# A recommendation tower on one core: layers set between gram pieces, first ids sent first, and three subtractions moved to GpSimd

### What is the reference?

```python
e = stack([tbl_f[ids[:, f]] for f in range(26)], axis=1)     # 512 x 26 x 128, fp32
v = concatenate([dense[:, None, :], e], axis=1)              # 27 vectors a sample
pairs = einsum('bnd,bmd->bnm', v, v)[:, triu(27, k=1)]       # 351 products
z = concatenate([dense, pairs, dense], axis=1)               # 607
h = relu(z @ W_top1 + b_top1)                                # 512
h = relu(h @ W_top2 + b_top2)                                # 256
y = h @ W_top3                                               # 512 x 1
```

### Which lines change?

The sync engine sends the ids of the first group before the gather indices, and waits for them to land before it issues the other loads. GpSimd makes the low parts of picked tables 6, 8 and 10 (counted in the order of picking), ahead of its gathers number 13, 19 and 25; VectorE makes the other eight. On TensorE the pieces of a quarter's layers stand between pieces of the next quarter's gram, `layer1_dense` is split in two halves, and the turns come earlier in the list. `square` unfolds all three parts before it packs, in the first two quarters; in the last two it keeps the old order. The two banks of `turn_ps` are handed out in the new order (`USERS`).

```diff
+POOL_LOW = {6: 13, 8: 19, 10: 25}
...
+        def wait_low(eng, h):
+
+            n = sum(i <= h for i in POOL_LOW)
+            eng.wait_ge(low_dve, h + 1 - n)
+            if n:
+                eng.wait_ge(low_pool, n)
...
+            load_ids(0)
             sp.dma_start(idx[:], idx_in).then_inc(idx_here, DMA)
-            load_ids(0)
+            sp.wait_ge(ids_in[0], DMA)
             load_ids(1)
             load(1)
...
+            def lower(h):
+                w = slice(0, rows_on[h] * D)
+                pool.wait_ge(high_ready, h + 2)
+                if h >= HIGHS:
+                    pool.wait_ge(onehot_used, slots(GROUP_OF[h - HIGHS] + 1))
+                pool.tensor_tensor(low[:, h % HIGHS, w], tab[:, h % TABS, w],
+                                  high[:, h % HIGHS, w].bitcast(F32), ALU.subtract).then_inc(low_pool, 1)
...
                 for at in range(a, b):
+                    for h in POOL_LOW:
+                        if POOL_LOW[h] == t * NGA + at:
+                            lower(h)
                     f = GATHERED[at]
...
-            layer1_dense(0)
-            gram(0, 0, Q)
-
+            layer1_dense(0, 0)
+            gram(0, 0, 10)
+            layer1_dense(0, 1)
             turn(6)
+            gram(0, 10, 23)
+            turn(7)
+            gram(0, 23, 27)
+            turn(8)
+            gram(0, 27, Q)
+
+
+            turn(9)
+            gram(1, 0, 4)
             turn_pairs(0, 0)
-            turn(7)
+            gram(1, 4, 8)
+            turn_pairs(0, 1)
             layer1_pairs(0, 0, 0)
-            turn_pairs(0, 1)
             layer1_pairs(0, 0, 1)
+            gram(1, 8, 12)
+            turn_pairs(0, 2)
             layer1_pairs(0, 1, 0)
-            turn_pairs(0, 2)
             layer1_pairs(0, 1, 1)
-            turn(8)
+            gram(1, 12, 16)
             layer1_pairs(0, 2, 0)
             layer1_pairs(0, 2, 1)
-            a, b = PARTS[1]
-            gram(1, 0, a)
-            layer1_dense(1)
-            gram(1, a, b)
+            gram(1, 16, 20)
+            turn(10)
+            turn(11)
+            gram(1, 20, 24)
             layer2(0, 0)
-            turn(9)
-            gram(1, b, Q)
+            gram(1, 24, 28)
+            layer1_dense(1, 0)
+            layer1_dense(1, 1)
+            gram(1, 28, Q)
 
             layer2(0, 1)
+            turn(12)
+            gram(2, 0, 4)
             turn_pairs(1, 0)
...
+                if t + 1 < T - 1:
+
+                    for r in range(NR):
+                        unfold(r)
+                    for r in range(NR):
+                        pack(r)
+                else:
+                    for r in range(NR):
+                        unfold(r)
+                        pack(r)
...
                 for h in members(g):
-                    lower(h)
+                    if h not in POOL_LOW:
+                        lower(h)
```

More of the change, by code:

```diff
@@ L52 @@
 COPIER = [A, A, A, A] + [A, V, A, A] + [A, A, A, V] + [A, V, A, V, V]
[L55 to L59, removed]
+POOL_LOW = {6: 13, 8: 19, 10: 25}
+USERS = [0, 1, 2, 3, 4, 5, 6, 7, 8, 9, (0, 0), (0, 1), (0, 2), 10, 11, 12, (1, 0), (1, 1), (1, 2), 13, 14,
+         (2, 0), (2, 1), (2, 2), 15, 16, (3, 0), (3, 1), (3, 2)]
 WARM = 16
@@ L150, in build @@
         high_ready = sem("high_ready")
-        low_ready = sem("low_ready")
+        low_dve = sem("low_dve")
+        low_pool = sem("low_pool")
         vt_hot = sem("vt_hot")
@@ L200, in load @@
                 if h >= TABS:
-                    sp.wait_ge(low_ready, h - TABS + 1)
+                    wait_low(sp, h - TABS)
                 sp.dma_start(tab[:, h % TABS, 0:rows_on[h] * D], tables[PICKED[h]]).then_inc(tab_in[h], DMA)
@@ L271, in pick @@
                         if part == 1:
-                            pe.wait_ge(low_ready, h + 1)
+                            wait_low(pe, h)
                         for k in range(n):
@@ L283, in pick @@
                     pe.wait_ge(high_ready, hs[-1] + 2)
-                    pe.wait_ge(low_ready, hs[-1] + 1)
+                    wait_low(pe, hs[-1])
                     for k in range(n):
@@ L327, in keep_busy, with layer1_dense @@
                     pe.matmul(tail_ps[:, 1].rearrange("p c b -> p (c b)"), warm[:, 0:P], warm[:], start=True, stop=True)
-            def layer1_dense(t):
+            def layer1_dense(t, half):
                 if t == 0:
@@ L334, in layer1_dense @@
                 else:
-                    pe.wait_ge(h1_act, CH * t)
-                    pe.wait_ge(h1_dve, CH * t)
-                for o in range(C1):
+                    pe.wait_ge([h1_act, h1_dve][half], CH * t)
+                for o in range(half * CH, (half + 1) * CH):
                     pe.matmul(h1_ps[:, o // CH, o % CH, :], w1_dense[:, 0, o * P:(o + 1) * P],
@@ L397, in _ @@
             turn(5)
-            layer1_dense(0)
-            gram(0, 0, Q)
+            layer1_dense(0, 0)
+            gram(0, 0, 10)
+            layer1_dense(0, 1)
             turn(6)
+            gram(0, 10, 23)
[5 more added lines that the diff above has]
+            gram(1, 0, 4)
             turn_pairs(0, 0)
-            turn(7)
+            gram(1, 4, 8)
+            turn_pairs(0, 1)
             layer1_pairs(0, 0, 0)
-            turn_pairs(0, 1)
             layer1_pairs(0, 0, 1)
+            gram(1, 8, 12)
+            turn_pairs(0, 2)
             layer1_pairs(0, 1, 0)
-            turn_pairs(0, 2)
             layer1_pairs(0, 1, 1)
-            turn(8)
+            gram(1, 12, 16)
             layer1_pairs(0, 2, 0)
             layer1_pairs(0, 2, 1)
-            a, b = PARTS[1]
-            gram(1, 0, a)
-            layer1_dense(1)
-            gram(1, a, b)
+            gram(1, 16, 20)
+            turn(10)
+            turn(11)
+            gram(1, 20, 24)
             layer2(0, 0)
-            turn(9)
-            gram(1, b, Q)
+            gram(1, 24, 28)
+            layer1_dense(1, 0)
+            layer1_dense(1, 1)
+            gram(1, 28, Q)
             layer2(0, 1)
+            turn(12)
+            gram(2, 0, 4)
             turn_pairs(1, 0)
-            turn(10)
+            gram(2, 4, 8)
+            turn_pairs(1, 1)
             layer1_pairs(1, 0, 0)
             layer1_pairs(1, 0, 1)
-            turn_pairs(1, 1)
             layer3(0)
+            gram(2, 8, 12)
+            turn_pairs(1, 2)
             layer1_pairs(1, 1, 0)
             layer1_pairs(1, 1, 1)
-            turn_pairs(1, 2)
-            turn(11)
+            gram(2, 12, 17)
             layer1_pairs(1, 2, 0)
             layer1_pairs(1, 2, 1)
[L434 to L437, removed]
+            gram(2, 17, 22)
+            turn(13)
+            gram(2, 22, 27)
             layer2(1, 0)
-            gram(2, b, Q)
+            layer1_dense(2, 0)
+            layer1_dense(2, 1)
+            gram(2, 27, Q)
             layer2(1, 1)
+            turn(14)
             turn_pairs(2, 0)
-            turn(12)
             layer1_pairs(2, 0, 0)
@@ L450, in _ @@
             turn_pairs(2, 2)
-            turn(13)
             layer1_pairs(2, 2, 0)
             layer1_pairs(2, 2, 1)
-            turn(14)
+            turn(15)
             layer2(2, 0)
+            turn(16)
             layer2(2, 1)
[L457 to L460, removed]
+            gram(3, 0, 17)
             layer3(2)
-            layer1_dense(3)
-            gram(3, a, Q)
+            layer1_dense(3, 0)
+            layer1_dense(3, 1)
+            gram(3, 17, Q)
             keep_busy(KEEP)
@@ L554, in _ @@
             copy_turned(act, act.copy, 6)
+            copy_turned(act, act.copy, 7)
+            copy_turned(act, act.copy, 8)
+            copy_turned(act, act.copy, 9)
             copy_pairs(0, 0)
-            copy_turned(act, act.copy, 7)
             copy_pairs(0, 1)
             copy_pairs(0, 2)
-            copy_turned(act, act.copy, 8)
             relu1(0)
-            copy_turned(act, act.copy, 9)
+            copy_turned(act, act.copy, 10)
+            relu2(0)
+            copy_turned(act, act.copy, 12)
             copy_pairs(1, 0)
-            relu2(0)
-            copy_turned(act, act.copy, 10)
             copy_pairs(1, 1)
+            copy_y(0)
             copy_pairs(1, 2)
-            copy_y(0)
             relu1(1)
+            relu2(1)
+            copy_turned(act, act.copy, 14)
             copy_pairs(2, 0)
-            relu2(1)
-            copy_turned(act, act.copy, 12)
             copy_pairs(2, 1)
+            copy_y(1)
             copy_pairs(2, 2)
-            copy_y(1)
             relu1(2)
-            copy_turned(act, act.copy, 14)
             relu2(2)
@@ L610, in lower @@
                 dve.tensor_tensor(low[:, h % HIGHS, w], tab[:, h % TABS, w],
-                                  high[:, h % HIGHS, w].bitcast(F32), ALU.subtract).then_inc(low_ready, 1)
+                                  high[:, h % HIGHS, w].bitcast(F32), ALU.subtract).then_inc(low_dve, 1)
             def square(t):
```

(7 more changed lines are left out.)

### What does the profiler show before the change?

One profiled execution on the slowest core, in us unless ns is written; L12 is line 12 of the kernel. 1 busy time (PEld: TensorE's weight loads), 2 busy tenths in 40 slices (PEclk: granted clock), 3 DMA queues, 4 the chain that ended last, 5 costly groups with the idle time before them and its releaser, 6 DMA issues.

```text
span 116.3 us, 3475 instructions
## 1 busy us (share of the span) xinstructions
PE 102.4 (88%) x1516; PEld 81.6 (70%) x1516; DVE 63.2 (54%) x132; ACT 39.1 (34%) x65; POOL 68.5 (59%) x70
## 2 busy tenths in 40 slices
PE   5988989699999999999985899999984999775892
PEld 2434868488888788888864698877873979572880
DVE  0089999999999999995100810081201604208021
ACT  4353394760770940710310540242200424300122
POOL 3378878877777777777677677677677000000000
PEclk9999999999999999999999999999999599999999
DMA  3799887999993111121122212122222100000000
GB/s 79 234 350 362 247 268 258 310 423 397 387 391 110 45 45 48 45 70 48 45 59 59 51 52 66 51 52 61 54 56 62 28 0 0 6 0 6 0 6 0
DMA packets 5543, 14.05 MB, mean 121 GB/s; under 512 B 1620, under 2 KB 2008, under 8 KB 5528
## 3 DMA queue, kind: packets, MB, share of 16 engines
q1 hardware_dynamic: 3320, 9.37, 22.1%
q0 software_dynamic: 1920, 3.94, 12.3%
q10 hardware_dynamic: 288, 0.52, 1.6%
HBM read 13.82 MB, written 0.00 MB: 119 GB/s over the span
## 4 chain that ended last, share of the span: by engine, by line
PE 70%; DVE 14%; issue 8%; DMA 4%; ACT 2%; SPq 0%; DVEq 0%
PE h_ps L290 15%; PE gram_ps L290 14%; PE h_ps L353 11%; PE gram_ps L319 11%; DVE onehot L602 8%; PE tail_ps L366 6%; PE turn_ps L301 5%; DMA ids_all<-in_hot_ids 4%; DVE low L610 3%; PE h_ps L338 3%; PE tail_ps L379 2%; PE turn_ps L346 2%; ACT VT L499 1%; DVE Z L618 1%; PE gram_ps L278 1%
## 5 line engine op out<-in xcount | busy, mean ns | idle before, releaser
L256 POOL DMA_INDIRECT emb<-in_tbl,idx x60 | 67.5, 1125 | 21.0 <-issue 18.0
L602 DVE TENSOR_SCALAR onehot<-ids_all,row 128x1024 fp32r<-128x1024 int16 (+1 forms) x60 | 34.0, 635 | 5.0 <-DMA ids_all<-in_hot_ids 5.0
L290 PE MATMUL h_ps<-onehot,high 128*128 128x512 f32 x44 | 17.3, 393 | 1.1 <-DVE onehot L602 1.1
L618 DVE STREAM_TRANSPOSE Z<-gram_ps 128x192 f32<-128x192 f32 (+1 forms) x12 | 5.6, 465 | 23.4 <-PE gram_ps L319 23.4
L319 PE MATMUL gram_ps<-VT 128*27 128x27 f32 x1024 | 13.0, 193 | 5.7 <-issue 4.3
L290 PE MATMUL gram_ps<-onehot,high 128*128 128x512 f32 x44 | 17.5, 397 | 0.4 <-ACT VT L499 0.4
L290 PE MATMUL gram_ps<-onehot,low 128*128 128x512 f32 x44 | 17.2, 390 | 0.0
L290 PE MATMUL h_ps<-onehot,low 128*128 128x512 f32 x44 | 17.2, 390 | 0.0
L319 PEld LDWEIGHTS gram_ps<-VT 128*27 128x27 f32 x1024 | 10.7, 104 | 8.3 <-issue 6.7
L494 ACT CAST high<-tab 128x1024 fp32r<-128x1024 f32 (+1 forms) x10 | 11.3, 1148 | 15.0 <-PE gram_ps L290 5.6
L353 PE MATMUL h_ps<-ZT,w_pair 128*128 128x128 f32 x96 | 14.6, 295 | 1.4 <-issue 1.4
(11 more groups left out here) (38 smaller groups left out, 78.7 us busy)
## 6 DMA issues: line engine op xcount, KB each, us to landing
tab<-in_tbl SPq DMA_DIRECT2D x6, 512.0 KB, 5.5
tab<-in_tbl SPq DMA_DIRECT2D x4, 640.0 KB, 7.1
ids_all<-in_hot_ids SPq DMA_DIRECT2D x4, 256.0 KB, 5.8
emb<-in_tbl,idx POOLq DMA_INDIRECT x60, 2.7
w_pair<-in_w_pair SPq DMA_DIRECT2D x1, 768.0 KB, 9.6
tab<-in_tbl ACTq DMA_DIRECT2D x2, 256.0 KB, 4.1
w_dense<-in_w_dense SPq DMA_DIRECT2D x1, 512.0 KB, 6.8
w<-in_w SPq DMA_DIRECT2D x1, 512.0 KB, 10.7
```

The source lines that it names most:

```text
L256: pool.indirect_dma_start(emb[:, t % EMBS, at, :], None, tables[f], bass.IndirectOffsetOnAxis(idx[:, t, f:f + 1], 0)).then_inc(gathered[t ...
L290: last = pe.matmul(hot_ps[g % 2][:, j, :], w, onehot[:, (slots(g) + k) % RING, j, :], start=(part == 0 and k == 0), stop=(part == 1 and k ...
L602: dve.tensor_scalar(onehot[:, s % RING, 0:len(GROUPS[g]), :], ids_all[:, fs, :], row[:, at + k:at + k + 1], None, ALU.is_equal).then_inc(o ...
L618: dve.transpose(Z[:, a0 - 1:a1 - 1, :], src[:, a0:a1]).then_inc(z_ready, 1)
```

### How fast was the old version?

| what | before |
|---|---|
| time, median of 3 runs | 118.17 us (117.72 to 118.47) |
| the profiled execution's own time | 118.14 us |
| its span | 116.3 us |
| TensorE busy | 102.4 us, 88% |
| VectorE busy | 63.2 us, 54% |
| GpSimd busy | 68.5 us, 59% |
| ScalarE busy | 39.1 us, 34% |
| gathers, issue to landing | 2.7 us (median of 60) |

### Faster or slower?

Slower: a run takes 4.1% more time than it did.

| what | after |
|---|---|
| time, median of 4 runs | 122.63 us (121.94 to 123.40); before, beside it: 117.94 us |
| ratio to before | 1.041, 95% interval 1.031 to 1.051 |
| the profiled execution's own time | 123.40 us |
| its span | 121.6 us |
| TensorE busy | 105.9 us, 87% |

The change made the kernel 4% slower. Ratios leave out executions more than 1.5% above the fastest of their kernel; medians hold them all. Gathers are counted from 0, in the order of GpSimd's list. The chain of waits of the kernel after answers the earlier trace rows: its shares by engine, then pieces by start us, us, what.

A forecast was written before the change was run, and what follows sets the result against it. TensorE (busy 88%) and GpSimd's sixty gathers were taken to set the end: 81 + 35.6 + 8 - 3 gives a 121.5 us span, 1.9 more as timed, 3 off for a faster GpSimd: 120.5 us, range 114.5 to 123.5.

The forecast's parts named there:

- GpSimd needs 2.3, 2.8 and 2.8 us for the low parts: GpSimd's three low parts (1024, 1280, 1280 columns): estimated at 2.2 ns a column, 7.9 us together, moving later gathers back.
- TensorE stalls about 2 us at the first low part: Picking on TensorE: the first low part stands before a gather started at 30.18 us; picking stalls some 2 us.
- The gather that completes the third quarter lands near 81 us, and 40.6 us of work follow: End of third quarter: landing moves from 73.3 to about 81 us; then 35.6 + 8 - 3 us are left.
- The new order wants that gather near 71 us: TensorE's turn completing the third quarter: the new order wants its last gather near 71 us instead of 80.4.
- The sum, a span of 121.5 us: Whole span: 81 + 35.6 + 8 - 3 gives about 121.5 us, 1.9 more as timed.
- this allowance: Final forecast time: 3 us taken off in case GpSimd is faster than estimated.
- The one-hots start 1.5 us sooner: Front of the kernel: the one-hots' ids, which took 4.92 us to land, may land 1.5 us earlier.
- Spreading the layers removes gaps, about 4 us: TensorE: layers spread between gram pieces may remove gaps such as one of 1.38 us, about 4 us in all.
- The way to the other side: Early gathers run unhindered and hide the low parts; with saved front and gaps, 115 us; chance of faster 0.37.

### Why was the prediction right?

The kernel went from 117.94 to 122.63 us, 4% slower; 120.5 us was predicted, with a range of 114.5 to 123.5. **The main cause: three subtractions put into GpSimd's queue (the low parts of three picked tables) take 8.27 us there, every gather behind them moves back, and the new order of the layers wants those gathers sooner than the old one did.** The old order came to the turn (TensorE's transposes of gathered rows) that completes the third quarter at 80.38 us; the new one, with nothing late, comes to it at about 73 us. Gather 44 (counted from 0), the last one that this turn needs, started at 78.56 us in place of 70.59 us, and the chain of waits runs along GpSimd's queue up to it. When the queue was put back by six extra gathers instead, with every subtraction on VectorE, the kernel took 122.2 us, 5.0% over the kernel before, the whole loss; with the subtractions back on VectorE and nothing put in their place it took 115.4 us, 1.3% under the kernel before.

Point by point:

- *GpSimd needs 2.3, 2.8 and 2.8 us for the low parts, scaled from a 128-column operation.* Right: 2.41, 2.90 and 2.96 us. The Trainium skill ("GPSIMD Engine Reference", section "Performance versus the Vector engine") states 4497 ns for an addition of 2048 fp32 columns on GpSimd and 2293 ns on VectorE, 1.96 to 1. This case's traces agree, with 2412 ns for a subtraction of 1024 columns against VectorE's 1208 ns before the change, 2.0 to 1.
- *TensorE stalls about 2 us at the first low part.* Right in size, wrong in place: it waited 2.5 us at the second. This stall is not what the kernel lost by: with the low parts moved ahead so that TensorE never waits for one, the kernel took 123.7 us.
- *The gather that completes the third quarter lands near 81 us, and 40.6 us of work follow.* Right in the numbers: it landed at 81.04 us, its turn ended at 81.4, and 40.2 us followed. The 40.6 were 35.6 from before, 8 for work that the new order leaves behind this turn, less 3 for gaps. With the subtractions back on VectorE 39.2 us followed the same turn, so the order by itself adds 3.6 and not 5. In the change TensorE's granted clock fell behind its wait for this gather, and the work from that turn to the next took 5.6 us in place of 4.2; the sum had no such term, so part of its closeness is luck.
- *The new order wants that gather near 71 us.* Not in the change: the picks (the matmuls of the small tables) ended 7 us late, so TensorE came to the turn at about 79 us and waited there 1.5 us in all.
- *The sum, a span of 121.5 us.* Measured 121.6. As timed that is 123.4 us, which is what the profiled execution took, 0.8 above the median. The predicted time was put 3 us below it in case GpSimd was quicker than estimated; it was not, and without this allowance the prediction would have been 0.8 us too high and not 2.1 too low.
- *The one-hots start 1.5 us sooner.* They started 1.13 us sooner (5.02 against 6.15 us), and it was worth nothing, which the prediction did not see. The sync engine waits for the first ids before it issues the second table, so that load went out at 5.38 in place of 2.15 us, ScalarE rounded the table at 10.23 in place of 7.75 us, and the fourth group of picks began at 25.15 in place of 22.28 us. With the old order of the loads put back the kernel took 122.4 us, the same: gather 44 still started at 77.72 us.
- *Spreading the layers removes gaps, about 4 us.* Right. Without the low parts on GpSimd, the work behind the picks took 54.6 us in place of 59.1, and the new order alone, with the old loads and VectorE's low parts, made the kernel 2.9% faster (95% interval 1.9 to 3.8).
- *The way to the other side: the early gathers run unhindered and hide the low parts.* They did not: the first thirteen gathers took 23.6 us in place of 25.1, with one of 4.79 us among them.

What the prediction lacked is that the low parts cost twice. Six gathers left out behind them brought gather 44 back to 71.0 us, and the kernel was still 1.7% slower than before (95% interval 0.7 to 2.7), where it is 1.3% faster with the subtractions back on VectorE: the picks were late too, beneath the late gathers. TensorE's wait for a low part is not all of that. With none waited for, the picks still ended 4.3 us later than with every subtraction on VectorE, while VectorE's one-hots (its matrices for the picks) took 42.3 us in place of 34.0 beside GpSimd's subtractions.

### What carries over to other kernels?

An engine that is idle 40% of the time can still have a full queue: ask when the consumer of the last item behind the insertion needs it, and whether the same change makes that consumer come sooner. Two late inputs hide each other; to learn which sets the end, delay one without the other and bring one forward without the other, rather than only undo the edit. Work that is moved to another engine can stop the engine it came from: compare the durations of that engine's other instructions before and after. A first load sent ahead helps only if the next ones are not held back for it.

### What did the hardware show that was not expected?

VectorE's one-hots stood still while GpSimd subtracted. They took, after the change (ns: least, median, most):

```profile
L635 DVE TENSOR_SCALAR onehot<-ids_all,row x60: 468/736/3775, 5.0 to 57.9; 128x1024 fp32r<-128x1024 int16 x36, 128x512 fp32r<-128x512 int16 x24
```

and a stretch of VectorE's timeline about the first low part on GpSimd (29.66 to 32.07 us): three one-hots in 4.65 us, at 0.74 us each otherwise, so 2.4 us more, as long as GpSimd's instruction of 2.41 us.

```profile
28.64 4.65 DVE L635 TENSOR_SCALAR onehot<-ids_all,row 128x1024 fp32r<-128x1024 int16 x3
```

All one-hots took 42.6 us after and 34.0 before, 8.6 us more, about the 8.27 us of GpSimd's three instructions, while VectorE's own subtractions fell only from 14.0 to 10.2 us. So the move took no work off VectorE; it lost nearly 5 us by it. With six extra gathers on GpSimd instead, the one-hots took 34.0 us, so the issuing of gathers does not do it. The Trainium skill ("SBUF — State Buffer", section "Who interferes with whom") says that VectorE, in a mode that uses two ports and that its `tensor_scalar` can enter, contends with GpSimd for a shared pair of ports, and that whichever issues second "fully blocks (not throttle)". The traces agree on the full block, 3775 ns at most against a median of 736; whether the one-hots ran in that mode no row says. On who comes first they don't bear it out: by the profile the long one-hot, the second of the three above, began near 29.35 us, 0.3 us before GpSimd's instruction, and it was the one-hot that waited.

TensorE's clock fell after some of its waits. Windows of the kernel after (TensorE busy, granted clock, DMA share, GB/s):

```profile
19.40:23.40 4.00, 3.98 (x10) 0.57 0.97 328
23.40:43.30 19.90, 17.47 (x83) 1.00 0.68 252
43.30:47.20 3.90, 3.87 (x10) 0.56 0.13 34
```

Both stretches near 0.5, the level of 1.2 GHz, follow a wait of 2.45 us. Behind the second, a group of 40 picks took 10.8 us in place of 9.35. A third such stretch, 0.56 and 0.58 in the windows 81.04 to 83.00 and 83.00 to 85.00 us, follows the waits of 0.50 and 0.97 us for the last gathers of the third quarter. In the profiled execution with the low parts undone the clock stayed at 1.00 over the whole span, though the same first wait of 2.4 us was there, so the wait alone did not decide it; what else did isn't settled here.
